# Linear attention: denominator sums in 64x64 quadrants, and a logarithm in four operations

## What was changed

The two matmuls of a denominator step, each over 128 rows and into 128 rows, become four, each over 64 rows and into 64 rows. The two of b = 1 come to stand in the other 64 rows of the other bank, and the logarithm, one operation before, becomes four of 64 rows each that put every block back where it was. The signals stay the same; they are given by the last of the four.

```diff
-                            for b in range(2):
-                                mm = nc.tensor.matmul(bank[PB + b][:, 0:W], table("headsum"), qk[:, c, b, :], start=True, stop=True)
+                            for r in range(2):
+                                for b in range(2):
+                                    mm = nc.tensor.matmul(bank[PB + r][half(r ^ b), 0:W], table("headsum")[half(r), D * r:D * r + D],
+                                                          qk[half(r), c, b, :], start=True, stop=True)
                             mm.then_inc(s["den"].sem, 1)
...
                             act.wait_ge(s["den"].sem, s["den"].at(S, c))
-                            nc.scalar.activation(dl[:, c, :, :], got, ACT.Ln, bias=att_eps).then_inc(s["den_log"].sem, 1)
+                            for r in range(2):
+                                for b in range(2):
+                                    last = nc.scalar.activation(dl[half(r), c, b, :], bank[PB + r][half(r ^ b), 0:W], ACT.Ln,
+                                                                bias=att_eps[half(r ^ b), :])
+                            last.then_inc(s["den_log"].sem, 1)
```

## The computation

```python
keys = jax.nn.elu(jnp.einsum('bsd,hdk->hbsk', x, Wks)) + 1.0
queries = jax.nn.elu(jnp.einsum('bsd,hdk->hbsk', x, Wqs)) + 1.0
values = jnp.einsum('bsd,hde->hbse', x, Wvs)
kv_cum = jnp.cumsum(jnp.einsum('hbsk,hbsd->hbsdk', keys, values), axis=2)
numerator = jnp.einsum('hbsdk,hbsk->hbsd', kv_cum, queries)
denominator = jnp.einsum('hbsk,hbsk->hbs', jnp.cumsum(keys, axis=2), queries)
node = numerator / (denominator[..., None] + 1e-9)
out = jnp.einsum('hbsd,hde->bse', node, Wo)
```

## Baseline

| | |
|---|---|
| median of 3 runs | 2477.25 us (2476.35 to 2480.32) |
| profiled execution | 2475.18 us, its span 2473.4 us |
| TensorE busy over the span | 2182.3 us (88%) |
| VectorE, ScalarE, GpSimd busy | 1750.5, 1264.0, 196.2 us |
| in 400 to 500 us, inside the stage | TensorE 93.44, VectorE 72.58, ScalarE 57.48, GpSimd 17.89 us |
| granted TensorE clock there | 1.00 |

### One profiled run, no edit

One profiled execution on the slowest core, in us unless ns is written; L12 is line 12 of the kernel. 1 busy time (PEld: TensorE's weight loads), 2 busy tenths in 40 slices (PEclk: granted clock), 3 DMA queues, 4 the chain that ended last, 5 costly groups with the idle time before them and its releaser, 6 DMA issues. The chain is left out here.

```text
span 2473.4 us, 52117 instructions
## 1 busy us (share of the span) xinstructions
PE 2182.3 (88%) x21354; PEld 1134.7 (46%) x21354; DVE 1750.5 (71%) x2174; ACT 1264.0 (51%) x2369; POOL 196.2 (8%) x228
## 2 busy tenths in 40 slices
PE   4799999999988699988866999997859999999999
PEld 2366666666643222236633666664523333333333
DVE  0377777777744466649976888885477777777777
ACT  1655555555545344463375888886423333333332
POOL 0021111111110000001101111110000000000000
PEclk8799999999999799999997999998579999999999
DMA  8000000000000000000000000000100000000000
GB/s 265 1 2 2 2 2 2 2 2 2 2 1 1 1 1 1 1 0 3 3 1 1 2 2 2 2 2 2 38 3 9 9 5 9 9 9 9 9 5 13
DMA packets 9919, 26.93 MB, mean 11 GB/s; under 512 B 4564, under 2 KB 7636, under 8 KB 8660
## 3 DMA queue, kind: packets, MB, share of 16 engines
q1 hardware_dynamic: 5328, 16.46, 1.9%
q10 hardware_dynamic: 4356, 7.14, 1.1%
HBM read 18.81 MB, written 4.78 MB: 10 GB/s over the span
## 5 line engine op out<-in xcount | busy, mean ns | idle before, releaser
L1256 ACT ACTIVATE e_silu<-banks 128x984 f32<-128x984 f32 (+3 forms) x209 | 207.1, 991 | 429.4 <-PE banks L1194 427.5
L1283 DVE TENSOR_TENSOR e_prod<-banks,e_silu 128x984 f32<-128x984 f32 (+3 forms) x209 | 247.0, 1182 | 141.1 <-ACT e_silu L1256 132.4
L827 DVE TENSOR_TENSOR a_sc<-banks,const 128x1168 f32<-128x1168 f32 x128 | 175.4, 1370 | 150.2 <-PE banks L674 150.2
L1287 DVE TENSOR_TENSOR e_hg<-banks,e_prod 128x984 f32<-128x984 f32 (+3 forms) x209 | 246.9, 1181 | 7.2
L1194 PE MATMUL banks<-normed,e_w 64*128 64x492 f32 (+2 forms) x836 | 228.8, 624 | 0.0
L1219 PE MATMUL banks<-e_hg,e_w 128*64 128x492 f32 (+2 forms) x836 | 218.3, 601 | 0.7 <-DVE e_hg L1287 0.7
L1199 PE MATMUL banks<-normed,e_w 64*128 64x492 f32 (+2 forms) x836 | 208.0, 574 | 0.3 <-DVE e_prod L1283 0.3
L1656 ACT ACTIVATE s_pr<-s_pr,s_mx 128x128 f32<-128x128 f32 x512 | 156.6, 392 | 18.4 <-DVE s_mx L1717 18.4
L687 PE MATMUL banks<-a_sc,a_xt 128*64 128x292 f32 x1024 | 154.9, 423 | 0.8 <-ACT a_gs L768 0.8
L751 ACT ACTIVATE a_relu<-banks 128x584 f32<-128x584 f32 x128 | 84.1, 657 | 108.0 <-PE banks L643 105.1
L445 PE MATMUL banks<-n_sq,const 128*128 128x492 f32 (+1 forms) x190 | 115.8, 697 | 22.0 <-ACT n_sq L495 21.7
(11 more groups left out here) (234 smaller groups left out, 4084.4 us busy)
## 6 DMA issues: line engine op xcount, KB each, us to landing
image<-in_x SPq DMA_DIRECT2D x4, 2048.0 KB, 16.9
out_h<-resid SPq DMA_DIRECT2D x18, 246.0 KB, 2.0
resid<-in_txt ACTq DMA_DIRECT2D x1, 4096.0 KB, 18.8
e_w<-in_w SPq DMA_DIRECT2D x4, 340.0 KB, 5.6
w_tok<-in_wtok SPq DMA_DIRECT2D x2, 400.0 KB, 5.1
spare<-in_const ACTq DMA_DIRECT2D x1, 713.0 KB
c_raw_pick<-in_const SPq DMA_DIRECT2D x1, 704.0 KB, 8.0
const<-in_const ACTq DMA_DIRECT2D x1, 701.0 KB
```

The costliest lines, as they stand in the source:

```text
L827: nc.vector.tensor_tensor(sc[:, ring, :, :], psum[:, SCB:SCB + 4, 0:W], table("causal")[:, 0:W].unsqueeze(1).broadcast_to([128, 4, W]), AL ...
L1256: nc.scalar.activation(silu[0:n, :, 0:w], psum[0:n, AB:AB + 2, 0:w], ACT.Silu).then_inc(s["silu"].sem, 1)
L1283: nc.vector.tensor_tensor(prod[0:n, :, 0:w], psum[0:n, BB:BB + 2, 0:w], silu[0:n, :, 0:w], ALU.mult).then_inc(s["product"].sem, 1)
L1287: nc.vector.tensor_tensor(hg[0:n, at % RING, :, 0:w], psum[0:n, SPB:SPB + 2, 0:w], prod[0:n, :, 0:w], ALU.mult).then_inc(s["gated"].sem, 1)
```

## Measured

New time over old: 1.0529, so slower.

| | before | after |
|---|---|---|
| median | 2476.8 us (2471.0 to 2480.32, 4 runs) | 2608.57 us (2594.21 to 2613.64, 4 runs) |
| ratio to before | | 1.0529, 95% interval 1.0501 to 1.0557 |
| profiled execution, its span | 2475.18, 2473.4 us | 2604.66, 2602.9 us |
| first to last logarithm of the stage (their starts) | 113.1 to 699.2 us | 114.2 to 838.3 us |

The kernel became 132 us slower. The stage accounts for all of it: from its first to its last logarithm it took 586.1 us before and 724.1 us after, 138.0 us more, while the two spans differ by 129.5 us. What follows the last logarithm took 1764.6 us against 1774.2 before, so it got shorter by 9.6 us; within it lies a stretch of 20 us behind the softmax attention in which the granted clock was 0.84 (1856 to 1876 us) against 0.59 (1720 to 1740 us before).

A forecast was written before the change was run, and what follows sets the result against it. TensorE, busy over nine tenths of each 18.6 us round, and a chain of waits before the scores set the time. Net 0.5 - 0.2 - 0.49 us over 32 rounds, about -5 us, shaded to -4, gave 2473 us (2462 to 2485).

The forecast's parts named there:

- Quadrants gain about 0.49 us at each of two places in a round: Denominator matmuls of both halves: four 64-row matmuls share the array, taking about 0.49 us off each place.
- the longer logarithm did hide: Second half of a round, where TensorE works without a gap: 0.49 us is gained and the longer logarithm costs nothing.
- Four logarithms take 1.75 us, 1.0 more than the one: ScalarE, after the denominators: about 0.50 us for one of 292 columns, following each other at about 0.42.
- GpSimd's product takes 1.43 us: Product between exponential and scores, in the first half's chain; the sum gave no term for any change in its length.
- The chain grows by 0.5 us: Waits from the first half's denominator matmuls through logarithm, exponential and product to the scores: 1.0 - 0.49 = 0.5 us longer.
- 0.2 us come back behind the chain: Behind the first half's scores: transposes that waited for ScalarE's exponential get its result earlier, about 0.2 us a round.
- The sum: Per round of the stage: net 0.5 - 0.2 - 0.49, -0.15 to -0.2 us, times 32 about -5 us, shaded to -4.
- The strongest way to the slower side, 2488 us: Four logarithms follow at 0.55 us without overlap, chain grows 0.9 us, nothing recovered behind; slower by over 0.2% had 0.20.

## Afterwards

### Why the prediction was wrong

The prediction was 2473 us, with 2462 to 2485 as the range and 0.20 for a loss; the kernel took 2608.57 us against 2476.8. The main cause is TensorE's clock. The longer logarithm, and a product on GpSimd that it made longer too, made TensorE wait 2.17 us in every round in front of the scores, and its granted clock fell from 1.00 to 0.50 behind each of these 31 waits, for 263 us in all. With matmuls of constants put into the wait, and nothing else changed, the kernel took 2502.67 us: 106 of the 132 us went, with the chain of waits as long as it was. Point by point:

- **Quadrants gain about 0.49 us at each of two places in a round: right.** With the quadrants and a single logarithm the round took 17.63 us against 18.62, and the kernel 2443.77 us, 34 less than before. (The terms given for it, 0.97 us less 0.46, make 0.51.) In the second half of a round the longer logarithm did hide, as predicted: with the wait filled that stretch took 9.61 us against 10.11.
- **Four logarithms take 1.75 us, 1.0 more than the one: the mechanism right, the term too small.** They took 2.03 us, so 1.28 more. One takes 498 ns, as estimated (0.50), but they follow each other at 0.51 us and not at 0.42. With the matmuls of before and the four logarithms staying in their own rows they took 1.79 us, and started 0.40, 0.50 and 0.40 us apart: the first two read and write one half of the rows and the last two the other. The estimate held for neighbours in the same half and not for the pair that changes it. In the kernel after every pair changes the half, on the side that is read or on the side that is written. The Trainium skill ("ScalarE: Activation LUTs", "What ACT_TABLE_LOAD costs") states about 280 ns plus 0.833 ns a column for an operation whose bias is a pointer, for 128 rows, and an overlap of about 93 ns back to back. By that, as an estimate, one of 292 columns takes 523 ns and they follow at 430. Measured were 498 ns; the overlap agrees for neighbours in the same half (0.09 to 0.10 us) and was absent for those that change it.
- **GpSimd's product takes 1.43 us: wrong by 0.71.** Its lengthening was not in the sum at all. The prediction moved the product later by the longer logarithm and did not ask what it would then run beside. Before, it began at 507.41, ahead of VectorE's running sum (508.28, which was the one lengthened, to 1.78 us). After, the running sum began first (508.53) and the product (508.96) took 2.14 us. With the running sum moved ahead the product took 1.42 us throughout, and the kernel 2528.4 us. The Trainium skill ("SBUF — State Buffer", "Who interferes with whom") states that a VectorE instruction with two inputs in SBUF contends with a GpSimd one that reads SBUF, and that issue order decides who blocks. These rows agree with both.
- **The chain grows by 0.5 us: it grew by 1.51** (5.85 against 4.34), that is 1.28 + 0.71 - 0.50, and 0.02 of rounding and signals. Without the change of the matmuls, with four logarithms alone, it grew by 2.01 us.
- **0.2 us come back behind the chain: right at the high clock.** With the wait filled, that stretch took 3.96 us against 4.17.
- **The sum, and the step that failed.** Per round the prediction had 0.5 - 0.2 - 0.49. With the measured terms it is 1.51 - 0.21 - 0.50 = 0.80 us, times 32 about +26 us, which is the 25 us measured with the clock held up. So the two mis-sized terms, the logarithms and the product, alone would have turned the sign. What put the time far outside is the step that failed: the sum lengthened the chain in front of the scores, and with it TensorE's wait, but priced all of TensorE's work at the full clock and put the clock at nothing, without a reason. The runs showed 106 us in its place. The wait is the 0.16 us of before, plus the 1.51 us of longer chain, plus the 0.5 us by which TensorE comes sooner, 2.17 us. The shorter matmuls lengthen the wait too: work taken from TensorE ahead of a chain that doesn't get shorter becomes idle time. So the 34 us that the quadrants gained alone were not there beside four logarithms, where the kernel with the matmuls of before took 2593.04 us.
- **The strongest way to the slower side, 2488 us, was the right direction with too small a price**: it let the chain grow by 0.9 us but asked neither what the product would meet nor what TensorE does after standing still.

### What to carry to other kernels

Before giving one engine less work at the cost of another, add up the wait that TensorE is left with, from both sides: what the chain grows by and what TensorE's own work ahead of it shrinks by. If TensorE is nearly always busy at the full clock and the change puts a wait like the 1.46 and 2.17 us of these runs into each round, price the work behind the wait at the lower level as well; here that was four times the cost of the chain itself. Two changes that gain and lose at the same wait are not to be added up from runs of each alone. And when an operation of GpSimd or VectorE moves in time, look at what the other does in its new place. To tell clock from chain, fill the wait with matmuls nobody needs: what the kernel gains by them is the clock's part.

### What the runs showed of the hardware that was not expected

- A wait of TensorE as short as 1.46 us a round was followed by a granted clock of 0.57 over a stretch of 4 us behind it, where waits of 0.16 to 0.56 us in the kernel before left it at 1.00.
- The same wait did not always have the same effect. The clock fell behind all 31 waits of 2.17 us in the kernel after, behind 21 of 31 of the same length with the matmuls of before and four logarithms, and behind 29 of 31 waits of 1.46 us with the running sum moved ahead. In the kernel after the low stretches lasted about 10 us in 23 rounds and about 3 in 8. What decides between these was not tried.
- Four logarithms of 64 rows that stay in their rows start 0.40, 0.50 and 0.40 us apart; the 0.50 is where both sides go over to the other half of the rows. In the kernel after each of the four reads or writes another half than the one before it, and all are 0.51 us apart. So 0.1 us was lost at a change of half without any row being moved. Whether the moving costs something besides stays open, as every pair in the kernel after has one operation that moves rows.
- GpSimd's product of 584 columns took 1.42 us when no running sum ran beside it, and 2.14 or 2.40 us when VectorE's running sum had begun 0.43 or 0.17 us ahead of it: the later the sum has to run on, the longer the product. Where the product had begun first, the running sum took 1.78 us in place of 1.36.
